# Three scaled copies a tile on ScalarE, fewer column operations, one division, and a new order of rounds in a four-block fp32 kernel

**Trace summary.** The page is one execution under the profiler, slowest core; times in us unless marked ns, Lnnn a source line. Parts: engine busy times, 40 slices in busy tenths (PEclk is TensorE's granted clock), DMA queues, the critical chain, the costliest instruction groups (busy, mean ns, idle before and its releaser), DMA issues. The chain is left out here.

```text
span 775.2 us, 15801 instructions
## 1 busy us (share of the span) xinstructions
PE 633.3 (82%) x4745; PEld 489.6 (63%) x4745; DVE 623.9 (80%) x2267; ACT 449.1 (58%) x1107; POOL 174.8 (23%) x216
## 2 busy tenths in 40 slices
PE   3778356898788793779999999999998689999990
PEld 2555223676667681557878778877896467577760
DVE  6769569999997886867888889888878378988877
ACT  1842124887778772546666565665577227765642
POOL 4423311111000010100011041104024431544435
PEclk9979756999999995989999999999999889999995
DMA  9601289900200025000011121112110223344455
GB/s 325 237 29 35 67 265 350 334 9 9 109 15 8 2 109 216 28 1 2 15 28 43 41 86 42 43 28 85 54 42 30 92 88 105 114 128 129 133 171 170
DMA packets 50157, 74.02 MB, mean 95 GB/s; under 512 B 5212, under 2 KB 42044, under 8 KB 48924
## 3 DMA queue, kind: packets, MB, share of 16 engines
q1 hardware_dynamic: 43644, 59.09, 24.0%
q0 software_dynamic: 4560, 12.72, 4.6%
q10 hardware_dynamic: 1872, 1.21, 0.5%
HBM read 39.44 MB, written 33.56 MB: 94 GB/s over the span
## 5 line engine op out<-in xcount | busy, mean ns | idle before, releaser
L657 POOL TENSOR_TENSOR rstd<-powin,nhalf 128x1 f32<-128x1 f32 x51 | 38.1, 751 | 338.3 <-DVE powin L724 270.9
L2091 PE MATMUL bank<-arm 128*128 128x256 f16 x768 | 95.5, 275 | 2.3 <-DVE arm L1142 2.3
L1473 ACT COPY arm<-bank 128x512 f32<-128x512 f32 (+5 forms) x135 | 70.8, 565 | 44.2 <-PE bank L1855 31.1
L2091 PEld LDWEIGHTS bank<-arm 128*128 128x128 f16 x768 | 75.6, 99 | 18.8 <-issue 3.3
L1723 ACT ACTIVATE armW<-bank 128x512 f16<-128x512 f32 x64 | 38.0, 594 | 67.3 <-PE bank L2091 67.2
L2315 PE MATMUL bank<-arm 128*128 (+1 forms) x378 | 68.1, 317 | 0.8
L1549 ACT ACTIVATE arm<-arm,nmC 128x256 f32<-128x256 f32 x128 | 57.2, 505 | 10.9 <-DVE nmC L989 10.1
L1995 PE MATMUL bank<-arm 128*68 128x128 f32 x512 | 61.8, 275 | 0.6 <-ACT arm L1473 0.6
L1995 PEld LDWEIGHTS bank<-arm 128*68 128x68 f32 x512 | 58.0, 142 | 2.5 <-issue 1.2
L690 POOL DMA_INDIRECT ytab<-arm x47 | 45.2, 961 | 63.7 <-ACT arm L1775 63.7
L2249 PE MATMUL bank<-arm 128*128 128x256 f16 x384 | 53.8, 278 | 3.1 <-issue 3.0
(11 more groups left out here) (295 smaller groups left out, 1579.7 us busy)
## 6 DMA issues: line engine op xcount, KB each, us to landing
xtab<-hid SPq DMA_DIRECT2D x3, 5848.0 KB, 36.3
arm<-in_w_moe SPq DMA_DIRECT2D x25, 256.0 KB, 2.7
arm<-xtab SPq DMA_DIRECT2D x47, 136.0 KB, 2.1
arm<-ytab SPq DMA_DIRECT2D x3, 1024.0 KB, 6.8
arm<-in_kwT SPq DMA_DIRECT2D x1, 2048.0 KB, 8.7
arm<-in_qwT SPq DMA_DIRECT2D x1, 2048.0 KB, 8.1
arm<-in_vwT SPq DMA_DIRECT2D x1, 2048.0 KB, 8.1
arm<-in_owT SPq DMA_DIRECT2D x1, 1536.0 KB, 6.6
```

What stands on the lines that cost most here:

```text
L1473: A.copy(dst, src).then_inc(s, 1)
L2091: last = M(bank[g % 2][:, S * k:S * k + S], split_piece(kind, q)[:, w_, 512 * i + HD * at:512 * i + HD * at + HD], xT2[:, x_, i, S * b:S * ...
```

**Timings so far.**

| what | before |
|---|---|
| time, median of 3 | 777.39 us (775.07 to 779.87) |
| profiled execution, its own time | 777.61 us |
| its span in the profile | 775.2 us |
| mean granted TensorE clock | 0.928 |
| busy: TensorE, VectorE, ScalarE, GpSimd | 633.3, 623.9, 449.1, 174.8 us |

**Task.**

```python
x = x + tanh(g_xattn[0]) * routed_ffn(layernorm(x), tokens, ctx)       # A: four experts by token number
x = x + tanh(g_ffn[0]) * L0_ffn(layernorm(x))                          # B: quantised gated FFN, 256 -> 1024 -> 256
x = x + tanh(g_xattn[1]) * L1_xattn(layernorm(x), ctx, mask)           # C: 16 heads of 16, 256 keys, 8-bit linears
x = x + tanh(g_ffn[1]) * L1_ffn(layernorm(x))                          # D, E: causal attention, 16 experts, top 4

# B: _qlinear(x, w)
s  = max(abs(x), axis=-1) / 127.0 + 1e-5
xq = clip(round(x / s), -128, 127)                  # ternary weights, scale ws
y  = einsum('bsi,oi->bso', xq, wq) * s * ws         # gate, up; then down on silu(gate) * up

# C: _w8a8_linear(x, w, b), for the queries and for the output
sx = maximum(max(abs(x), axis=-1) / 127.0, 1e-8)
y  = einsum('bnc,oc->bno', clip(round(x / sx), -127, 127), qw) * (sx * sw) + b
o  = softmax(q k^T / 4 + mask) v                    # between the two
```

**Change tried.**

- The multiply and add with the magic number of three quantisations a tile (`quant_round`) becomes an activation on ScalarE (`rows`). VectorE signals `rows_ready` when the reciprocal is there and later subtracts the magic number (`rounded`), after `rows_rounded`. Each of the two semaphores is shared by the three quantisations; the counts come from `rows_plan`.
- The scale columns of block B are computed with two operations fewer, one product being made once for all tiles (`wpair`).
- The division of the attention output by its sums is one operation in place of four; the output projection's result goes through `ubuf` and not `obuf`.
- The front has nine lags, 16 rounds in place of 15, and each engine has a new order within a round; score banks and shared PSUM banks are handed out to match, and the key weights are split a round later.
- Two of the seven down slots whose low part GpSimd computed late in the attention stage are done by VectorE (`DN_FIRST`), and GpSimd does its five in one place.
- The mask and gate/up loads share their semaphores.

The diff, cut to its core:

```diff
@@ -112,7 +112,7 @@
             return arm[0:HALF, dn_at + 2 * D * s:dn_at + 2 * D * s + 2 * D]
-        DN_EARLY, DN_IN_D, DN_FIRST = 7, 7, 7
+        DN_EARLY, DN_IN_D, DN_FIRST = 7, 7, 5
         def dn_rows(s):
@@ -242,10 +242,10 @@
                 JOB[key] = len(JOB)
         ask(*(("A", j) for j in range(NA)))
-        LAGS = 8
+        LAGS = 9
         FRONT = T + LAGS - 1
         for i in range(FRONT):
-            for kind, lag in (('C', 3), ('B', 0)):
+            for kind, lag in (('C', 4), ('B', 0)):
                 if 0 <= i - lag < T:
                     ask((kind, i - lag))
         def ask_rows(b):
...
@@ -427,9 +428,9 @@
         MISC = {}
         READER = {"TxB": b_xqTs, "TqB": b_qTs, "Dn": b_x2, "TxC": c_xqTs, "qp": c_qf,
-                  "TqC": c_qTs, "To": c_o, "Toq": c_oqTs, "op": c_x3}
-
-        MISC_ORDER = (("TxB", 1), ("To", 6), ("TxC", 3), ("qp", 3), ("op", 7), ("Toq", 6), ("TqC", 3), ("TqB", 2), ("Dn", 2))
+                  "TqC": c_qTs, "To": rows_ready, "Toq": c_oqTs, "op": c_x3}
+
+        MISC_ORDER = (("TqB", 3), ("TqC", 4), ("Dn", 3), ("op", 7), ("Toq", 6), ("TxB", 1), ("TxC", 3), ("qp", 3), ("To", 5))
         def misc_plan():
             uses = []
@@ -443,7 +444,19 @@
         MISC_USES = misc_plan()
-        KEY_SPLITS = range(9, 13)
+        ROWS_READY, ROWS_ROUNDED = {}, {}
+
+        def rows_plan(places, order):
+
+            for i in range(FRONT):
+                for kind, lag in order:
+                    if 0 <= i - lag < T:
+                        places[kind, i - lag] = 1 + len(places)
+
+        rows_plan(ROWS_READY, (("C", 4), ("O", 6), ("B", 0)))
+        rows_plan(ROWS_ROUNDED, (("O", 6), ("C", 3), ("B", 0)))
+
+        KEY_SPLITS = range(10, 14)
         KV = [(kind, t) for t in range(T) for kind in "KV"]
@@ -451,9 +464,9 @@
             return (6, 0)[KV.index((kind, t)) % 2]
         SCORE_BANKS = (4, 5, 7)
-        SCORE_ORDER = (("t", 6, 5), ("s", 3, 4), ("t", 7, 5), ("t", 0, 4), ("t", 1, 4), ("t", 2, 4), ("s", 4, 4),
-                       ("s", 5, 4), ("t", 3, 4), ("s", 6, 4), ("s", 7, 4), ("t", 4, 4), ("t", 5, 4), ("s", 0, 3),
-                       ("s", 1, 3), ("s", 2, 3))
+        SCORE_ORDER = (("s", 6, 5), ("s", 7, 5), ("t", 4, 5), ("s", 0, 4), ("s", 1, 4), ("t", 5, 5), ("t", 6, 5),
+                       ("s", 2, 4), ("t", 7, 5), ("s", 3, 4), ("t", 0, 4), ("s", 4, 4), ("t", 1, 4), ("s", 5, 4),
+                       ("t", 2, 4), ("t", 3, 4))
         TURN = {}
         def score_plan():
...
@@ -523,7 +536,7 @@
                     sp.wait_ge(w_lo, SPLIT["gu", n - 2] + 1)
                 c = GU_ORDER[n]
-                sp.dma_start(stg[:, n % 2, :], w_moe[:, WCH * c:WCH * c + 4 * P]).then_inc(ld_gu[n % 2], 16)
+                sp.dma_start(stg[:, n % 2, :], w_moe[:, WCH * c:WCH * c + 4 * P]).then_inc(ld_turn[n % 2], 16)
                 if n == 1:
                     sp.wait_ge(w_lo, SPLIT["v", PIECES - 1] + 1)
@@ -674,12 +687,9 @@
                         for u in range(TB):
                             residual(TB * b + u)
                         if b == B - 2:
-                            for s in range(4):
+                            for s in range(DN_FIRST):
                                 dn_lo(s)
                         scatter_rows(b)
-                if k == JOB["E", TB * (B - 2) + TB - 1]:
-                    for s in range(4, DN_IN_D):
-                        dn_lo(s)
             scatter_rows(B - 1)
             for r in range(BLOCKS):
                 if r in (4, 6):
@@ -834,6 +844,7 @@
                 step(V.tensor_scalar(wsc[:, :], bank[5][:, 0:3], 1.0 / (F0 * D), 1e-5, ALU.mult, ALU.add))
                 run(V.tensor_scalar(thr[:, 0:3], wsc[:, :], 0.5, None, ALU.mult))
                 run(V.tensor_scalar(thr[:, 3:6], wsc[:, :], -0.5, None, ALU.mult))
+                run(V.tensor_scalar(wpair[:, :], wsc[:, 0:1], wsc[:, 1:2], 0.5 / 127, ALU.mult, ALU.mult))
                 settle()
             TERNARY = [w.rearrange("p c n -> p (c n)") for w in (gub[:, 0, :, :], gub[:, 1, :, :], dnb[:, :, :])]
@@ -884,11 +895,11 @@
                 step(V.tensor_reduce(cols[:, 0:1], h, AX.X, ALU.max, apply_absolute_value=True))
                 step(V.tensor_scalar(cols[:, 1:2], cols[:, 0:1], 1.0 / 127, eps, ALU.mult, eps_op))
-                step(V.reciprocal(cols[:, 2:3], cols[:, 1:2]))
-
-            def quant_round(h, cols, dst):
-
-                step(V.tensor_scalar(h, h, cols[:, 2:3], MAGIC, ALU.mult, ALU.add))
+                V.reciprocal(cols[:, 2:3], cols[:, 1:2]).then_inc(rows_ready, 1)
+
+            def rounded(key, h, dst):
+
+                dve.wait_ge(rows_rounded, ROWS_ROUNDED[key])
                 return V.tensor_scalar(dst, h, MAGIC, None, ALU.subtract)
             def b_stats(t):
@@ -899,15 +910,18 @@
             def b_front(t):
                 h = hbuf[:, 1, :]
+                if t >= 1:
+                    dve.wait_ge(b_xq, t)
                 step(ln_norm(("B", t), xs[:, t, :], h))
                 quant_scale(h, cb[:, t, :], ALU.add, 1e-5)
-
-                run(V.tensor_scalar(cb[:, t, 3:4], wsc[:, 0:1], cb[:, t, 1:2], 0.5, ALU.mult, ALU.mult))
-                run(V.tensor_scalar(cb[:, t, 4:5], wsc[:, 1:2], cb[:, t, 1:2], None, ALU.mult))
+                run(V.tensor_scalar(cb[:, t, 3:4], cb[:, t, 1:2], thr[:, 0:1], None, ALU.mult))
+                run(V.tensor_scalar(cb[:, t, 5:6], cb[:, t, 1:2], cb[:, t, 1:2], wpair[:, 0:1], ALU.mult, ALU.mult))
+
+            def b_rounded(t):
+
                 if t >= 1:
                     dve.wait_ge(b_xqTp, t)
-                quant_round(h, cb[:, t, :], qb[:, 0, :]).then_inc(b_xq, 1)
-                step(V.tensor_tensor(cb[:, t, 5:6], cb[:, t, 3:4], cb[:, t, 4:5], ALU.mult))
+                rounded(("B", t), hbuf[:, 1, :], qb[:, 0, :]).then_inc(b_xq, 1)
             def b_hidden(t, j):
@@ -921,10 +935,9 @@
                 col = cb[:, t, :]
                 step(V.tensor_reduce(col[:, 6:7], pB, AX.X, ALU.max, apply_absolute_value=True))
-                step(V.tensor_scalar(col[:, 6:7], col[:, 6:7], col[:, 5:6], 1.0 / 127, ALU.mult, ALU.mult))
-                step(V.tensor_scalar(col[:, 6:7], col[:, 6:7], 1e-5, None, ALU.add))
+                step(V.tensor_scalar(col[:, 6:7], col[:, 6:7], col[:, 5:6], 1e-5, ALU.mult, ALU.add))
                 step(V.reciprocal(col[:, 7:8], col[:, 6:7]))
-                run(V.tensor_scalar(col[:, 7:8], col[:, 7:8], col[:, 5:6], None, ALU.mult))
+                run(V.tensor_scalar(col[:, 7:8], col[:, 7:8], col[:, 5:6], 127.0, ALU.mult, ALU.mult))
                 V.tensor_scalar(col[:, 0:1], col[:, 6:7], wsc[:, 2:3], tg[:, 2:3], ALU.mult,
                                 ALU.mult).then_inc(b_cols, 1)
@@ -950,9 +963,12 @@
                     dve.wait_ge(c_qTp, t)
                 step(ln_norm(("C", t), xs[:, t, :], h))
                 quant_scale(h, cc[:, t, :], ALU.max, 1e-8)
+
+            def c_rounded(t):
+
                 if t >= 1:
                     dve.wait_ge(c_xqTp, t)
-                quant_round(h, cc[:, t, :], qb[:, 1, :]).then_inc(c_xq, 1)
+                rounded(("C", t), hbuf[:, 2, :], qb[:, 1, :]).then_inc(c_xq, 1)
             def c_query(t):
...
@@ -993,24 +1009,27 @@
                 dve.wait_ge(c_oT, t + 1)
                 if t >= 1:
+                    dve.wait_ge(c_o, t)
+                o4 = bank[misc_bank("To", t)][:, 0:XG * XA].rearrange("p (g a) -> p g a", g=XG)
+                heads = rdC[:, :].rearrange("p (g j) -> p g j", g=XG)
+                step(V.reciprocal(heads, o4[:, :, XG * XD:XA]))
+                step(V.tensor_tensor(obuf.rearrange("p (g j d) -> p g j d", g=XG, d=XD),
+                                o4[:, :, 0:XG * XD].rearrange("p g (j d) -> p g j d", d=XD),
+                                heads[:, :, :, None].broadcast_to([P, XG, XG, XD]), ALU.mult))
+                quant_scale(obuf, cc[:, t, 4:8], ALU.max, 1e-8)
+
+            def c_out_rounded(t):
+
+                if t >= 1:
                     dve.wait_ge(c_oqTp, t)
-                o4 = bank[misc_bank("To", t)][:, 0:XG * XA].rearrange("p (g a) -> p g a", g=XG)
-                step(V.reciprocal(rdC[:, :].rearrange("p (g j) -> p g j", g=XG), o4[:, :, XG * XD:XA]))
-                for g in range(XG):
-                    run(V.tensor_tensor(obuf[:, 64 * g:64 * g + 64].rearrange("p (j d) -> p j d", d=XD),
-                                        o4[:, g, 0:XG * XD].rearrange("p (j d) -> p j d", d=XD),
-                                        rdC[:, 4 * g:4 * g + 4, None].broadcast_to([P, XG, XD]), ALU.mult))
-                settle()
-                quant_scale(obuf, cc[:, t, 4:8], ALU.max, 1e-8)
-                quant_round(obuf, cc[:, t, 4:8], oq[:, :]).then_inc(c_o, 1)
+                rounded(("O", t), obuf, oq[:, :]).then_inc(c_o, 1)
             def c_back(t):
                 dve.wait_ge(c_op, t + 1)
-                dve.wait_ge(c_o, min(t + 2, T))
```

(200 more changed lines are left out.)

88 lines of the change are left out of this document (18 added, 70 removed).

**Effect.** The edit saved 2.6% of the run time.

| what | before | after |
|---|---|---|
| time, median of 4 runs each | 777.76 us | 756.25 us (755.61 to 757.46) |
| ratio | | 0.9737, 95% interval 0.9703 to 0.9771 |
| profiled execution, its own time | 777.61 us | 755.61 us |
| its span | 775.2 us | 753.8 us |
| mean granted TensorE clock | 0.928 | 0.928 |

The account below looks back on a forecast made before the run. VectorE, 94% full, was taken to pace the front stage, then ScalarE after the change: 1.1 us less a tile, 8.8 for eight, minus 3 by judgement, net about 6. Forecast 771 us, range 760 to 782.

Parts of the forecast that it names:

- What leaves VectorE: Front stage: three copies (1.05 us), two column operations (0.31) and cheaper division (0.39) leave VectorE, 1.75 a tile, 14.0 for eight.
- What comes to ScalarE: Front stage: ScalarE gets three activations of 128x256 a tile at 0.505 us, 1.5 a tile, 12.1 for eight tiles.
- The pace passes to ScalarE: Front stage: ScalarE at 15.7 us a tile overtakes VectorE at 15.0; period 16.7, 1.1 less, 8.8 for eight tiles.
- I take 3 us back, by judgement: Front stage: three nearly equal engines fill worse, and an added round with handoffs lengthens filling and draining, costing 3 us.
- The estimate of the period: Front stage before the change: 134 us of VectorE work for eight tiles, 16.8 each, at 94% full a 17.8 us period.
- The slower way: Front stage: VectorE-ScalarE handoffs stand behind other work, engines fill to only 87%, period 18.0, longer drain, 783 us in all.
- For the down slots ... I count nothing.: Down slots that move from GpSimd to VectorE: no gain or loss counted.

**Why the prediction was right about the work and wrong about the time.**

The forecast was 771 us, with a range from 760 to 782; the kernel took 756.25, 21.5 less than before. The main cause of the 21.5 us is the front stage, blocks B and C. From the first end of block B to the last end of block C it got 17.6 us shorter, because VectorE paces it and got 14.1 us less to do (166.0 us busy before, 151.9 after), and because in the new order it also waits less: 3.5 us. The move of the copies and the new order have to come together: with the copies put back on VectorE in the new order the kernel took 766.0 us and its front 8.1 us more; with the copies on ScalarE in the old order it took 783.4 us, slower than before.

- *What leaves VectorE.* The sum was 14.0 us for eight tiles: 8.4 from the copies and 5.6 from the division and the column operations. Over the whole front, from the first scale column of tile 0 to the last end of block C, VectorE was busy 13.8 us less. The total was right, by two errors that cancel. The fewer operations alone gave 3.8 us and not 5.6: the sum counted the four old divisions at their durations, 0.87 us a tile, but they overlap and keep the engine 0.62, so one of 0.42 gives back 0.20 and not 0.39. The copies gave 10.0 and not 8.4: the step behind them, the subtraction, now mostly finds its data ready, overlaps with the operation before it, and adds 0.20 us to it in place of 0.29.
- *What comes to ScalarE.* I took 0.505 us for a copy from the exponentials, 12.1 in all; it took 0.61, which makes 14.6. But these overlap with their neighbours too: against the kernel with the copies on VectorE, ScalarE's busy time rose by 10.0 us only (448.9 and 458.9). The Trainium skill, page "ScalarE: Activation LUTs", section "What ACT_TABLE_LOAD costs", has the duration: 186 ns plus 0.833 ns an element, and about 93 ns for each per-partition operand. Its estimates for 256 elements are 399, 493 and 586 ns for none, one and two of them; the traces show 420, about 505 and 600 to 618, 2 to 5% more, in steps of 85 to 113 ns. The exponential has one such operand, the scaled copy two.
- *The step that failed: "The pace passes to ScalarE", which left 1.1 us less a tile, and "I take 3 us back, by judgement".* The pace did not pass. ScalarE came up to VectorE's fill from 150 to 225 us (71.9 of 75 us busy each), but over the whole front VectorE still has more to do, 166.1 us beside 150.4. With a plain copy added ahead of each of the 24 on ScalarE (10.2 us) the front grew by 2.5 us; with the copies back on VectorE (8.6 us busy) it grew by 8.1, though ScalarE had 8.5 less. A tile ended block B every 17.6 us in place of 20.0, 2.5 less (17.3 us over seven tiles) and not 1.1: 1.8 of it is VectorE's busy time and 0.7 its idle time. For the rest, the engines filled better and not worse: from the first to the last end of block B VectorE was idle 7.3 of 123.0 us, where it was idle 12.0 of 140.3. I charged the reordering with a loss of 3 us, and it was a gain of 6: with the copies on VectorE and all else as changed, the front was 6.3 us shorter than with the fewer operations alone in the old order (177.6 and 183.9 us), at the same busy time of VectorE from tile 0 on (176.2 and 176.0).
- *What the reordering gave* could be seen ahead. The row of VectorE's weight pieces before the change (line 1142) ends in 8.2 us idle for ScalarE, and the forecast used the row's busy time alone. In the front this wait was 6.8 us with the fewer operations in the old order and 0.3 in the new order, where VectorE takes its part of a piece a round after ScalarE's. That it makes up most of the 6 us is read from the waits; no run changed it alone.
- *The estimate of the period*, 17.8 us, was too short; a tile ended block B every 20.0. It took 13.4 us of key weights from the 147.7 that VectorE was busy from 125 to 290 us. But the 13.4 are eleven pieces up to 330 us, and three of them, 3.7 us, lie before 290. With 3.7 the same sum gives 18.0 us of work a tile and a period of 19.1. The rest is that filling and draining share the window, and an average over it isn't what a round takes.
- *The slower way.* Handoffs that stand behind other work, and 783 us, were named as the strongest way to the other side. That is what happened with the old order: 783.4 us, with VectorE 14.1 us in wait for the copies over the front. That the number agrees is luck: it was worked out for the new order, from a fill of 87%. As a forecast for the changed kernel it was wrong. Its order puts steps of other tiles between the reciprocal and the subtraction (`c_back`, two pairs of scores and `b_hidden` between `c_front` and `c_rounded`), and VectorE's waits for the copies come to 1.3 us in 24 handoffs.
- *"For the down slots ... I count nothing."* They are 3.7 us in the changed kernel by the spans: with all slots on GpSimd the kernel took 760.75 us. One slot stood behind eight scatters on GpSimd, and ScalarE, VectorE and TensorE behind it, 3.3 to 4.8 us, once, and the router's matmuls then fell into a stretch at half clock. On the kernel before, the same edit alone gave 1.1 us, which can't be told from nothing. I had GpSimd's busy share before me (12.5 of 50 us), which tells nothing of a queue.

The parts of the front add up: fewer operations 3.2 us, the new order 6.3, the copies in the new order 8.1, together 17.6 (187.1 to 183.9 to 177.6 to 169.5). The same move in the old order made the front 9.1 us longer, counted from tile 0, and the kernel 10.8 us slower (772.6 and 783.4). Each part of the front is the difference of two profiled executions; two fronts that were profiled twice repeated within 0.1 us. The slots, part of the 766.0 us kernel too, act behind the front. How much of the 6.3 us is the ninth lag, how much the places within a round, was not tried. Nor did any run give TensorE more or less to do, which was busy 93% from 150 to 225 us.

**What to carry to other kernels.**

In this stage, which one engine paces, work moved off it was worth nearly its whole busy time, although the receiving engine filled to 96% in a part of the stage. It still had less to do than the pacing engine over all tiles, and the handoffs had other tiles' steps between the two halves. The same move without a new order cost time (the front 8.2 us shorter in the new order, 9.1 longer in the old). So a split of an operation over two engines and the order of the rounds should be changed and judged together. Before that, look in the idle column for a step that two engines have in the same round, as the key weights here. Add up work by busy time, over all tiles, and not by mean durations; and take the busy time of a window and what you subtract from it from the same window. An engine with a low busy share can still hold a short piece of urgent work behind a long queue: look at what stands before the piece in that engine's order, not at its share.

**What the runs showed of the hardware.**

- A VectorE division of 128x64 takes 217 ns from start to end, one of 128x256 takes 424: 148 ns of a duration don't depend on its length, and 1.08 ns belong to a column (worked out from the two). Four of 128x64 that don't depend on each other took 0.62 us together and not 0.87. On ScalarE, 24 copies of 0.61 us raised the busy time by 10.0 us and not by 14.6. The Trainium skill, page "VectorE: DVE Perf Modes", section "The TRN2 errata — SBUF-src ops pay a fixed extra latency per instruction", gives (N + 151) / 0.96 ns for an fp32 addition of two tensors, an estimate of 424 ns at 256, which is what the trace shows, and of 224 at 64, where it shows 217.
- On one column, VectorE took 154 ns with immediate operands, 195 to 214 with one per-partition operand and 265 with two. So folding an operation of 154 ns into another by way of such an operand saves the 154 and costs 41 to 60.
- TensorE's clock, where the slots were changed: with all slots on GpSimd the granted clock fell to 0.5 (1.2 GHz in place of 2.4) after 5 us in which TensorE had been busy 1.6, and again after 5 us in which it had been busy 2.9. Six matmuls of 128x352 with it took 1.92 us in the low stretch and 1.06 out of it. The page "TensorE: Matmul & The Clock Gate" of the Trainium skill, "Part 1: The HAM clock gate", says that the default state is throttled and that activity releases it; the falls behind idle time agree. Why the low time was one stretch of 10.2 us with the slots alone changed and two, 3.4 and 6.8, before, the runs don't tell.
